# Moving the scratch place of the second basis in a two-layer graph kernel

**Profiler page.** One profiled execution on the slowest core, in us unless ns is written; L12 is line 12 of the kernel. 1 busy time (PEld: TensorE's weight loads), 2 busy tenths in 40 slices (PEclk: granted clock), 3 DMA queues, 4 the chain that ended last, 5 costly groups with the idle time before them and its releaser, 6 DMA issues.

```text
span 1325.4 us, 32181 instructions
## 1 busy us (share of the span) xinstructions
PE 1051.5 (79%) x6782; PEld 916.8 (69%) x6782; DVE 1114.0 (84%) x3821; ACT 825.7 (62%) x2334; POOL 1008.1 (76%) x801
## 2 busy tenths in 40 slices
PE   3789999999999999777899999999999997000000
PEld 2778888888888888666788988898888886000000
DVE  3569999999999899432598898988999999986776
ACT  1356666666666666332466666666666665987678
POOL 5777777788888888888677777778888888888800
PEclk9899999999999999999999999999999999555555
DMA  6886555566666743799844444457444449999996
GB/s 157 284 282 207 188 162 163 163 146 145 145 146 144 142 68 35 158 274 259 249 150 150 153 152 151 147 141 161 53 56 55 54 50 258 294 360 360 360 405 283
DMA packets 123760, 242.17 MB, mean 183 GB/s; under 512 B 18610, under 2 KB 76592, under 8 KB 123056
## 3 DMA queue, kind: packets, MB, share of 16 engines
q1 hardware_dynamic: 48368, 180.69, 37.5%
q0 software_dynamic: 69856, 57.85, 28.6%
q10 hardware_dynamic: 5488, 3.15, 0.8%
HBM read 137.06 MB, written 104.56 MB: 182 GB/s over the span
## 4 chain that ended last, share of the span: by engine, by line
PE 71%; DMA 13%; POOL 5%; issue 4%; DVE 3%; ACT 2%; SPq 2%; ACTq 0%; POOLq 0%; DVEq 0%
PE ps_b L1156 13%; PE ps_b L1152 13%; PE ps_b L1153 13%; PE ps_y L1056 12%; PE ps_x L1045 6%; DMA nodes<-store,put_i 5%; POOL nodes L496 5%; PE ps_m L1189 4%; PE ps_m L1188 4%; DMA xin<-nodes 4%; PE ps_g L1172 3%; PE ps_g L1177 3%; DMA store<-nodes 3%; ACT store L1022 2%; PE ps_m L1192 1%
## 5 line engine op out<-in xcount | busy, mean ns | idle before, releaser
L496 POOL DMA_INDIRECT nodes<-store,put_i x392 | 624.8, 1594 | 119.4 <-issue 102.6
L678 DVE SCALAR_TENSOR_TENSOR msg<-ps_b,coef_now,msg 128x128 f32<-128x128 f32 x2120 | 593.2, 343 | 32.7 <-ACT share L948 24.8
L948 ACT ACTIVATE share<-ps_b,coef_now 128x128 f32<-128x128 f32 x624 | 225.9, 371 | 265.8 <-PE ps_b L1156 260.6
L1152 PE MATMUL ps_b<-basis_hi,gT_hi 128*128 128x512 f32 x784 | 340.9, 435 | 2.6 <-ACT gT_hi L871 2.1
L1156 PE MATMUL ps_b<-basis_hi,gT_lo 128*128 128x512 f32 x784 | 309.3, 395 | 0.0
L1153 PE MATMUL ps_b<-basis_lo,gT_hi 128*128 128x512 f32 x784 | 306.5, 391 | 0.0
L523 POOL DMA_INDIRECT store<-in_x,src_i x196 | 192.3, 981 | 66.6 <-issue 59.1
L523 POOL DMA_INDIRECT store<-nodes,src_i x196 | 185.2, 945 | 64.1 <-issue 64.1
L1056 PE MATMUL ps_y<-loop_w,xT 128*128 128x128 f32 x1560 | 216.6, 283 | 13.1 <-DVE yout L735 9.5
L1056 PEld LDWEIGHTS ps_y<-loop_w,xT 128*128 128x128 f32 x1560 | 196.7, 198 | 22.2 <-issue 20.1
L1156 PEld LDWEIGHTS ps_b<-basis_hi,gT_lo 128*128 128x128 f32 x784 | 147.0, 187 | 34.5 <-DVE gT_lo L651 0.6
(11 more groups left out here) (98 smaller groups left out, 1301.9 us busy)
## 6 DMA issues: line engine op xcount, KB each, us to landing
nodes<-yout SPq DMA_DIRECT2D x96, 512.0 KB
store<-in_x SPq DMA_DIRECT2D x39, 640.0 KB, 17.9
store<-nodes SPq DMA_DIRECT2D x39, 640.0 KB, 17.7
out_rows<-store SPq DMA_DIRECT2D x39, 640.0 KB, 18.1
xin<-nodes SPq DMA_DIRECT2D x48, 512.0 KB
xin<-in_x SPq DMA_DIRECT2D x47, 512.0 KB
nodes<-store,put_i POOLq DMA_INDIRECT x392, 3.9
store<-same_d POOLq DMA_DIRECT2D x5, 1152.0 KB, 9.7
```

The source lines that it names most:

```text
L496: pool.indirect_dma_start(out=nodes[l][:, :], out_offset=bass.IndirectOffsetOnAxis(ap=put_i[:, c:c + 1], axis=0), in_=sums[:, c, :], in_of ...
L678: i = nc.vector.scalar_tensor_tensor(out=o, in0=y, scalar=cf, in1=sofar, op0=ALU.mult, op1=ALU.add)
L948: nc.scalar.activation(share[:, s, half, j, :], ps_b[half][:, j, NB // 2 - 1, :], ACT.Copy, scale=coef_now[:, s, j * NB + b:j * NB + b + 1 ...
L1152: nc.tensor.matmul(o, gT_hi[:, s, j, :], hi, start=True, stop=False)
```

**Starting point.**

| | before |
|---|---|
| time, median of 3 | 1327.22 us (1326.42 to 1328.72) |
| the profiled execution's own time | 1327.22 us |
| its span in the trace | 1325.4 us |
| busy, share of the span: PE / DVE / ACT / POOL | 79% / 84% / 62% / 76% |
| mean granted TensorE clock | 0.914 of full speed |
| scatters (L496) | 392, 1594 ns each |
| gathers (L523) | 196 at 981 ns, 196 at 945 ns |

**Task.**

```python
def _rgcn_layer(h, src, dst, rel, basis, w_comp, loop_w, bias):
    W = jnp.einsum('rb,bio->rio', w_comp, basis)          # 8 bases, 16 relations
    seg = dst.astype(jnp.int32) * N_REL + rel.astype(jnp.int32)
    agg = jax.ops.segment_sum(h[src], seg, num_segments=N_ENT * N_REL)
    agg = agg.reshape(N_ENT, N_REL, -1)
    msg = jnp.einsum('nri,rio->no', agg, W)
    out = msg + h @ loop_w + bias
    return jax.nn.relu(out)
h = _rgcn_layer(x, src, dst, rel, basis1, w_comp1, loop_w1, bias1)
h = _rgcn_layer(h, src, dst, rel, basis2, w_comp2, loop_w2, bias2)
return _layernorm(x + h)
```

**Modification.** The float32 copy of basis 2 goes to chunks 142 to 149 of `sums`, where that of basis 1 went, in place of chunks 0 to 7. SyncE's load of it waits until the scatters of layer 0 have left chunks 142 to 149 (the signal is given ahead of scatter 163 in place of scatter 21). In layer 1 GpSimd waits for the split ahead of gather 142 in place of gather 0.

```diff
-        basis_raw = [scratch(CH - 54, NB), scratch(0, NB)]
+        basis_raw = scratch(CH - 54, NB)
...
                 if l == 1:
                     sp.wait_ge(basis_room, 1)
-                    sp.dma_start(basis_raw[1], basis2.rearrange("b i o -> i b o")).then_inc(basis_in, 16)
+                    sp.dma_start(basis_raw, basis2.rearrange("b i o -> i b o")).then_inc(basis_in, 16)
                     sp.wait_ge(y_made, HALVES)
                     sp.dma_start(loop_w[:, :], loop_w2).then_inc(loop_in, 16)
...
-                    if l == 0 and c - SC + 1 == NB:
+                    if l == 0 and c - SC + 1 == CH - 54 + NB:
                         pool.sem_inc(basis_room, 1)
...
-                    if c == (0 if l else CH - 54):
+                    if c == CH - 54:
                         pool.wait_ge(basis_ok, l + 1)
...
-                nc.vector.tensor_tensor(basis_lo[:, :], basis_raw[l].rearrange("p b d -> p (b d)"),
+                nc.vector.tensor_tensor(basis_lo[:, :], basis_raw.rearrange("p b d -> p (b d)"),
...
-                nc.scalar.copy(basis_hi[:, :], basis_raw[l].rearrange("p b d -> p (b d)")).then_inc(basis_top, 1)
+                nc.scalar.copy(basis_hi[:, :], basis_raw.rearrange("p b d -> p (b d)")).then_inc(basis_top, 1)
```

More of the change, by code:

```diff
@@ L965, in _ @@
                     dense_turn(0)
-                    act.dma_start(basis_raw[0], basis1.rearrange("b i o -> i b o")).then_inc(basis_in, 16)
+                    act.dma_start(basis_raw, basis1.rearrange("b i o -> i b o")).then_inc(basis_in, 16)
                     act.dma_start(bias2_b[:, :], bias2.partition_broadcast(P)).then_inc(weights_in, 16)
```

**Estimate beforehand.** The prediction took the late basis split between the layers to delay the kernel: 1327.2 + 42 (delay) - 1.5 (dense turns) - 9 (final stage) = 1358.7 us. It forecast 1359 us, range 1346 to 1368.

**Effect.** Change in run time: +1.2%.

| | before | after |
|---|---|---|
| time, median | 1327.82 us (1326.42 to 1328.72, 4 runs) | 1343.48 us (1342.64 to 1346.07, 4 runs) |
| ratio to before | | 1.0122, 95% interval 1.0105 to 1.0140 |
| span of the profiled execution | 1325.4 us | 1340.5 us |
| first product with basis 2 on TensorE | 649.86 us | 669.45 us |
| VectorE begins the final stage | 1121.06 us | 1140.69 us |

Slower by 15.7 us; the forecast was 1359 us. That is 1.2%, and the forecast's "slower" meant more than 2%: by that mark the outcome is "same", which it gave 0.03. The page's slices of the kernel after show a hole on TensorE in the 17th slice (a 2) and the granted clock at 5 tenths there; up to the final stage the rest of the span is about as busy as before.

What follows compares the result with a forecast made beforehand.

Steps and rivals of the forecast that it cites:

- slower: Whole kernel: predicted outcome after the change, given chance 0.95, with 1359 us forecast.
- same: Whole kernel: predicted outcome of no change in time, given chance 0.03.
- which waits the change puts on the path: Between the layers: SyncE's loop_w and first two node-block loads wait behind the basis load, ScalarE's first copy behind the split.
- when the signal comes: End of layer 0: room signalled at about 575 us, when GpSimd comes to scatter 163, after scatter 162 at 573.61.
- a delay of 42 us: Between the layers: ScalarE's basis split starts at about 582 us, before at 539.88 us.
- nothing else moves: GpSimd: layer 0 scatters, gathers and layer 1 scatters keep their times, the last still ending at about 1260 us.
- the middle passes the delay on: Layer 1: dense turns give back 0 to 3 us; mixed and edge stages shift; final stage starts about 41 us later.
- what the final stage gives back: Final stage: 41 us less DMA sharing with scatters, 360 GB/s beside them, 405 after; 10 us, of which 9 taken.
- The rival of the prediction: Final stage: GpSimd's last scatters set the end, all delay vanishes, time stays 1327 us; no separate chance, "same" 0.03.

**Why the prediction was right in direction and wrong in size.**

**What happened, and its cause.** The change made the kernel 15.7 us slower (1343.48 us for 1327.82). The second basis now waits for chunks that the scatters of layer 0 leave late, and for the signal that they are free. Two things hang on that signal: SyncE's queue, in which the first node blocks of layer 1 stand behind the basis load, and ScalarE, where the basis split stands ahead of the first dense work. TensorE idled 21.2 us between the layers. With the basis at the same place and loaded later still (612.9 us for 552.4), but behind eight turns of node blocks and with the split behind ten dense turns, so that nothing waited for it, the kernel took 1.0003 times the time of before (0.9991 to 1.0015). With the basis at chunks 100 to 107, left before they are needed, it took 0.9995 times (0.9984 to 1.0006).

**Right: which waits the change puts on the path.** The prediction named both chains, the node blocks behind the basis load and ScalarE's split, and reckoned the delay by the split. In the trace the split was 16.6 us late (556.45 us for 539.88) and TensorE's first work on a node block 19.5 us (559.06 for 539.56), so the node blocks were the later of the two. Each holds nearly the whole loss by itself: with only the node blocks freed the kernel took 1341.8 us. With only the split freed it took 1347.4 us, and there TensorE also waited 1.9 us for the split, which then stood behind the twelve dense turns. Freeing both, but leaving SyncE to wait after the first two blocks, took 1340.2 us: blocks 2 and 3 were then behind it, and TensorE waited 15.4 us for them.

**Wrong: when the signal comes. This is the step that made the forecast of 1359 us miss.** The prediction took the signal for given when GpSimd starts scatter 163 in the trace, at about 575 us, and so a delay of 42 us. It came by 552.4 us, and the first dense work was 19.4 us late. In the program the signal stands behind the wait for scatter 149's landing, with 14 scatters in flight, and that landing is all it needed. Three runs show it, by the start of the SyncE load that the signal frees. With the basis at chunks 142 to 149 it went out 3.5 us after scatter 149 started (23 us before scatter 163 did); at chunks 170 to 177, 3.5 us after scatter 177 (23 us before 191); at chunks 100 to 107, 3.6 us after scatter 107 (23 us before 121). GpSimd's rows for scatters 150 to 162 lie mostly after a signal that follows them in the program: by the time such a row starts, the instruction stream can have passed it. The Trainium skill, GPSIMD Engine Reference, section Instruction dispatch, says of an add that GpSimd's sequencer pushes it onto a queue which the cores read. The traces agree with such an order for the scatters too: when the load went out, the rows of 12 scatters that stand ahead of the signal in the program had still to start.

The kernel before had shown this. SyncE's load of the 14th block of x is freed by a signal of the same build, ahead of scatter 141 of layer 1, behind the landing of 127. SyncE waited for it (`SPq L396 <- POOLq L495: 16.4, 1, 16.4`), the one long wait on scatters after 1120 us, of which the prediction said nothing. In its trace scatter 127, the load and scatter 141 stand so:

```profile
1124.25 1.56 POOL L496 DMA_INDIRECT nodes<-store,put_i  x1 [0.30 <-issue]
...
1127.74 0.33 SPq L396 DMA_DIRECT2D store<-in_x  x1
...
1151.54 1.56 POOL L496 DMA_INDIRECT nodes<-store,put_i  x1 [0.30 <-issue]
```

The load goes out 3.5 us after the first and 23.8 us before the second. Taken over to the basis (scatter 149 starts at 549.48 us in the kernel before), that gives a signal at 549.48 + 3.5 = 553 us, 22 us ahead of the 575 us of the prediction, and so a delay of about 20 us in place of 42.

**Right: nothing else moves, and the middle passes the delay on.** The prediction said that the scatters and gathers on GpSimd keep their times and that the dense, mixed and edge stages only shift. The scatters of layer 0 ran at their old times (scatter 163 at 575.34 us for 575.46), the gathers of layer 1 began at 640.5 us for 641.1, and the last scatter started at 1258.1 us for 1258.6. The prediction gave 0 to 3 us back in the dense turns and took 1.5; they gave back nothing: from TensorE's start to the first product with basis 2 110.4 us for 110.3.

**Near as a rate, too large as a sum: what the final stage gives back.** The prediction said that the final stage shares the DMA engines with the scatters for less time, and that each microsecond of delay gives back 0.24 us. On its delay of 41 us it took 9 us; for the delay that came, 19.6 us, the rate says 4.8 us, and 4.5 us were measured. With a signal 51 us later still (basis at chunks 170 to 177), the final stage started 74 us late and gave back 16.5 us, where the same rate says 18; its last scatter also started 5.5 us earlier than before. That more comes back with a longer delay is shown. That the rate fits so well is in part luck: a block of output takes about 6.0 us beside the scatters and 4.9 us after them, which by itself is 0.18 us for each microsecond, or 3.6 of the 4.5 us.

**The rival of the prediction**, that the last scatters set the end and would hide the delay, is out: those of layer 1 end at 1260 us in both kernels, and the end moved by 15.1 us.

**The sum as it should have been:** 19.6 us of delay, less 4.5 us, is 15.1 us in the spans of the profiled executions, and the median times moved by 15.7 us.

**What to carry to other kernels.**

To date a signal on an engine that queues its DMAs, look for what the semaphore wait ahead of it needs, and take the landing of that transfer; then check it against a consumer that the same kind of signal frees in the trace at hand. Scratch space that is cut from a buffer in use is free only when its occupant leaves, so give a late-needed tile the part that is left first, or take everything that does not need it out from behind its wait: in the queue, and on each engine. When a wait is moved to test it, move it behind all that it held, as one block further down the queue may wait just as long.

**What the runs showed of the hardware.**

The row of an indirect DMA on GpSimd can lie over 20 us behind the instruction stream. Between scatter 149 and the signal stand 13 more scatters in the program, and the signal was acted on (552.36 us) before all but one of them had started in the trace; the scatter behind the signal started 23 us later (575.34 us). TensorE's granted clock was 0.50 of full speed (the 1.2 GHz level) over the 19 us in which it idled between the layers (540 to 559 us), and four transposes of the first dense turn took 1.09 us where the same four take 0.60 to 0.66 us at 2.4 GHz. It cost no time that can be told here: the dense turns as a whole took as long as before (110.4 us for 110.3), where the kernel before had a short stretch at a lower clock of its own (0.61 from 559 to 562 us). After the longer hole of 70 us, with the basis at chunks 170 to 177, they took 112.1 us; how much of those 1.8 us is the clock is not shown.
